# Squaring a block's last chunk earlier on ScalarE, and adding the squares one projection tile later on TensorE

**Profile.** The page is one execution under the profiler, slowest core; times in us unless marked ns, Lnnn a source line. Parts: engine busy times, 40 slices in busy tenths (PEclk is TensorE's granted clock), DMA queues, the critical chain, the costliest instruction groups (busy, mean ns, idle before and its releaser), DMA issues.

```text
span 865.0 us, 13737 instructions
## 1 busy us (share of the span) xinstructions
PE 724.8 (84%) x4972; PEld 424.9 (49%) x4972; DVE 685.6 (79%) x1272; ACT 537.3 (62%) x1065; POOL 300.2 (35%) x285
## 2 busy tenths in 40 slices
PE   1257879989899799798997957666699999999997
PEld 0146556665575566655755733222244444444443
DVE  5486988979979889799788788799887577875761
ACT  3675657757857677677576642455666676676651
POOL 6002221202203213022022141367776556566540
PEclk9988989989999999999999986889899999999999
DMA  8202310110121101101111141300000000010011
GB/s 326 71 6 58 80 26 26 50 28 24 52 49 50 28 25 50 27 25 51 27 42 35 50 144 55 121 0 2 0 1 1 1 1 0 1 49 1 1 73 73
DMA packets 16419, 37.46 MB, mean 43 GB/s; under 512 B 3616, under 2 KB 3808, under 8 KB 15328
## 3 DMA queue, kind: packets, MB, share of 16 engines
q1 hardware_dynamic: 16352, 36.59, 14.3%
HBM read 27.41 MB, written 9.18 MB: 42 GB/s over the span
## 4 chain that ended last, share of the span: by engine, by line
PE 59%; DVE 17%; ACT 11%; issue 10%; POOL 2%; DVEq 0%; ACTq 0%; DMA 0%; POOLq 0%
PE pA L328 8%; PE pA L329 7%; PE pA L330 7%; PE f_pQ L1334 7%; PE f_pQ L1335 7%; PE f_pD L1346 4%; PE f_pD L1347 4%; PE f_pD L1348 4%; PE pY L399 3%; PE pS L407 3%; DVE late L945 2%; DVE xs L928 2%; POOL late L768 1%; ACT decay L592 1%; ACT L592 1%
## 5 line engine op out<-in xcount | busy, mean ns | idle before, releaser
L328 PE MATMUL pA<-m_xt_h,early_w_in_h 128*128 128x259 f16 x576 | 167.7, 291 | 39.4 <-DVE early_w_in_l L1085 23.2
L329 PE MATMUL pA<-m_xt_l,early_w_in_h 128*128 128x259 f16 x576 | 166.4, 289 | 0.0
L330 PE MATMUL pA<-m_xt_h,early_w_in_l 128*128 128x259 f16 x576 | 166.3, 289 | 0.0
L1453 POOL TENSOR_TENSOR f_parts_a<-f_parts_a,f_parts_b 128x512 f32<-128x512 f32 x88 | 114.9, 1305 | 118.5 <-DVE f_parts_b L1520 118.5
L768 POOL TENSOR_TENSOR late<-late 128x256 f32<-128x256 f32 (+2 forms) x96 | 69.8, 727 | 191.8 <-ACT late L617 186.7
L880 DVE SCALAR_TENSOR_TENSOR acc<-raw,conv_w,acc 128x256 f32<-128x256 f32 x216 | 108.6, 539 | 23.9 <-ACT raw L550 21.5
L1520 DVE SCALAR_TENSOR_TENSOR f_parts_a<-f_pQ,early_gsc,f_parts_a 128x512 f32<-128x512 f32 x88 | 65.8, 747 | 50.1 <-ACT f_parts_a L1380 40.9
L1380 ACT ACTIVATE f_parts_a<-f_pQ,early_gsc 128x512 f32<-128x512 f32 x88 | 60.4, 687 | 71.7 <-PE f_pQ L1335 71.1
L1334 PE MATMUL f_pQ<-early_w_in_l,early_word 128*128 128x512 f16 x176 | 71.9, 409 | 30.1 <-DVE f_parts_b L1520 14.2
L328 PEld LDWEIGHTS pA<-m_xt_h,early_w_in_h 128*128 128x128 f16 x576 | 60.0, 104 | 71.2 <-DVE early_w_in_l L1085 23.6
L548 ACT ACTIVATE acc<-pA,conv_b,conv_w 128x256 f32<-128x256 f32 x72 | 40.5, 563 | 50.2 <-PE pA L330 48.6
(11 more groups left out here) (215 smaller groups left out, 1565.1 us busy)
## 6 DMA issues: line engine op xcount, KB each, us to landing
late<-in_w_in SPq DMA_DIRECT2D x4, 1152.0 KB, 14.2
early_reused<-in_u SPq DMA_DIRECT2D x8, 512.0 KB, 3.7
seg_r<-seg_scratch SPq DMA_DIRECT2D x16, 256.0 KB, 5.1
late<-in_u SPq DMA_DIRECT2D x8, 512.0 KB, 3.9
x_scratch<-late SPq DMA_DIRECT2D x8, 512.0 KB, 2.7
out<-f_o SPq DMA_DIRECT2D x3, 1024.0 KB, 4.3
decay<-in_w_out SPq DMA_DIRECT2D x1, 2048.0 KB, 9.2
early_w_in_h<-x_scratch SPq DMA_DIRECT2D x2, 1024.0 KB, 6.0
```

Source lines behind the costliest of these rows:

```text
L328: nc.tensor.matmul(out, a_h, b_h, start=start, stop=False)
L329: nc.tensor.matmul(out, a_h, b_l, start=False, stop=False)
L330: return nc.tensor.matmul(out, a_l, b_h, start=False, stop=stop)
L1453: pool.tensor_tensor(a, a, part_b[:, gu, G % 2, :], ALU.add).then_inc(s_c, 1)
```

**Old kernel.**

- time, median of 3 runs: 866.32 us (865.42 to 868.95)
- profiled execution: 866.77 us, span 865.0 us
- mean granted clock: 0.947
- TensorE busy: 724.8 us (84%)
- VectorE busy: 685.6 us (79%)
- ScalarE busy: 537.3 us (62%)
- GpSimd busy: 300.2 us (35%)
- chain that ended last: TensorE 59%, VectorE 17%, ScalarE 11%, issue 10%

**Task.**

```python
zxbcdt = u @ W_in.T                      # 1024 z, 1024 x, 64 B, 64 C, 16 dt
xBC = silu(conv_b + sum(xp[:, w:w + l, :] * conv_w[:, w] for w in range(4)))
y = _chunked_ssd(x, dt, A, Bm, Cm)       # chunks of 64 rows, a state carried from chunk to chunk
y = y + x * D[None, None, :, None]
y = y.reshape(b, l, D_INNER)
y = y * silu(z)
y = y * rsqrt(mean(y * y, axis=-1, keepdims=True) + EPS) * norm_w
return y @ W_out.T
```

**Modification.** In the list of ScalarE the square of chunk 3 moves up in each step that has a next block: from behind the eviction of tile 6 to directly behind that of gate tile 10. On TensorE tile 7 (`third[:1]`) moves ahead of the square sums. The last step, without a next block, has the same order as before.

```diff
@@ tensor, step
             if proj:
                 tile(s + 1, first[1])
                 next_state(s, par, 3)
-                for k in [first[2]] + second:
+                for k in [first[2]] + second + third[:1]:
                     tile(s + 1, k)
             else:
                 head()
             square_sums(s, proj)
             if proj:
-                for k in third + IN_TAIL[0:3]:
+                for k in third[1:] + IN_TAIL[0:3]:
                     tile(s + 1, k)
@@ scalar, step
                 gate_in(s + 1, other, 10 - NCONV)
+            squares(s, par, 3)
+            if proj:
                 silu(s + 1, other, 0)
                 conv_in(s + 1, 5)
                 state(s, 3)
                 silu(s + 1, other, 2)
                 conv_in(s + 1, 6)
-            squares(s, par, 3)
-            if proj:
                 silu(s + 1, other, 3)
                 gate_in(s + 1, other, 11 - NCONV)
                 conv_in(s + 1, 7)
```

**Outcome.** The edit saved 3.4% of the run time.

The changed kernel takes 837.93 us (median of 4 runs, 836.73 to 838.49) against 866.82 us beside it: ratio 0.9663, 95% interval 0.964 to 0.9686.

The account below looks back on a forecast made before the run. VectorE was taken as the limit: TensorE could gain 3.7 + 1.7 - 1.2 = 4.2 us a block, VectorE allowed 3.2. Seven blocks give 22 us, less 2 for later waits: 846 us, 8 in 10 between 839 and 855.

Parts of the forecast that it names:

- The mechanism: Mixer's block loop: square at 348.1, GpSimd's adding ends near 350.6, before TensorE finishes its tiles at 351.2; its wait goes.
- a smaller wait: TensorE, tile put ahead of the sums: its bank's copy ends about 353.0, tiles end 351.8, so about 1.2 us stay idle.
- the fall of the clock: TensorE right behind the idle time: granted clock 0.57 for 4 us, costing about 1.7 us more a block.
- VectorE as the limit: VectorE's rsqrt chain cannot start earlier; waits behind it give back 4.3 us together; normalisation 2.9 to 3.6 us earlier, say 3.2.
- TensorE's own sum: TensorE per block: 3.7 us wait plus 1.7 clock less 1.2 new idle time, 4.2 us at most.
- one block for seven: Mixer loop: seven blocks have the change, each taken at 3.2 us, 22 us in all.
- the 2 us taken off: Deduction from the 22 us gain for waits that form later in the block, giving 846 us.
- The way to slower: Two conv evictions 0.6 us later push each block, freed time lost in other waits: 7 x 0.6 us, 870 us; slower 0.02.

**Why the prediction was wrong in size, and what made the kernel faster.**

**The cause.** The kernel gained 29 us, where 20 were forecast (846 us, range 839 to 855). Seven times in the mixer's loop TensorE stood idle for 3.7 us ahead of the square sums, and behind each of these waits it ran at half clock (granted clock 0.50) for some microseconds. TensorE waited for GpSimd, GpSimd for ScalarE's square, and ScalarE had the square ready to run (its input was there at 346.24, the gate copy was through at 348.07) but 4.2 us further down its list, at 352.30. Directly behind the gate copy it runs at once, and the wait is gone: the idle time of TensorE ahead of the sums in six blocks fell from 22.0 us to 0.0. With that one move alone, TensorE's order left as it was, the kernel took 836.21 us, as fast as the full change (837.93); with TensorE's half alone it took 842.65. With the wait left as it was, but TensorE kept busy in it by products without use, it took 853.81 us: some 12 of the 29 us are the clock's, and the other 17, by difference, the wait's, less the smaller waits that replace it.

**What held.** The mechanism did: the adding ends before TensorE comes to the sums, a smaller wait for ScalarE's copy ahead of tile 7 (the projection tile that the change moves) takes its place (1.2 us forecast, 1.12 measured; the forecast had TensorE through with its tiles at 351.2, where the trace has 351.33, which gives 1.1), and the fall of the clock goes as well (0.57 over 4 us behind the wait before, 1.00 after).

**Step that failed: VectorE as the limit.** The prediction had TensorE's gain at 4.2 us a block, then said that VectorE limits it, as its inverse-root chain could not start earlier and only 4.3 us of waits lay behind it, and came down to 3.2. Measured it is 3.80 in the later blocks (57.95 to 54.15 us). VectorE is not the limit: it ends its convolutions and then waits 1.39 us for TensorE. With the sums back ahead of tile 7, and only the square moved, the block became 0.36 us shorter still, and that wait shrank by as much: VectorE had the time to give. The chain's start, which the prediction took as fixed or some tenths later, moved as well: in the full change it lies 0.70 us earlier in its block (46.04 us behind the dt copy that opens the block, 46.74 before), as the 0.42 us wait is gone and the convolutions ahead of the chain took less time. The gain does not hang on it: with TensorE's tile moved alone the chain started where it had before (46.72), and the block still became 3.0 us shorter and the kernel 23 us faster. The 0.42 us of wait ahead of a chain say that VectorE was nearly as late as TensorE there; they do not say that it is late where the two meet next, after 4.3 us of waits.

**Step that failed: a loss left out of TensorE's own sum.** It was 3.68 + 1.7 - 1.2 = 4.2 us, and one term was missing. Two of ScalarE's copies that TensorE waits for now stand behind the square, and TensorE's wait for the first of them grew from 0.19 to 0.71 us. That 0.5 us was in the forecast only as a later arrival at the second wait, not as a loss. With 3.68 removed, 1.7 of clock regained, 1.12 and 0.52 put in, and 0.1 for shorter sums (0.61 to 0.50) the account gives 3.8, the measured gain. The forecast's own numbers, with that delay of 0.6 as a loss and no limit by VectorE, give 3.6 a block.

**Step that failed: one block for seven.** The forecast took its waits from 150 us on, behind the first of the seven (it ended at 120.73), and its clock from one block. That block is typical of the later five, but behind the first wait the clock read 0.76 over 14 us and behind the second 0.77 over 12 us, against 0.84 over 11 us. From square sums to square sums the first two intervals shrank by 5.4 and 4.6 us (59.56 and 58.80 to 54.14 and 54.16), not by 3.8. That is 2.4 us of what the forecast missed. Why the clock stayed low longer there was not tried.

**Step that failed: the 2 us taken off** for new waits later in the block. None formed: counted from the dt copy that opens a block, VectorE's instructions stand within 0.02 us of where they stood before, for the next 40 us. The gain was 8.6 us above the forecast: 7 x 0.6 from the limit put on the wrong engine, 2.4 from the first two blocks, 2 from this deduction. That these add up is in part luck. The interval to the last square sums, which holds the fall of the clock behind the seventh wait but no such wait, shrank by 1.95 us and not by 3.8, and in the profiled executions the stretch behind them, mostly the FFN, took 1.5 us less, which nothing in the change explains.

**The way to slower** that was named, two evictions 0.6 us later in each block, did appear as 0.5 us of wait, against 3.68 us of wait removed.

The page "TensorE: Matmul & The Clock Gate" of the Trainium skill, section "HAM oscillation — how this bites in real kernels", describes the same loss, a tensor engine that goes to half rate again in each round of a loop through a wait between bursts of products. By it the first products behind each such wait run at half rate, and the traces agree: before, the granted clock read 0.50 from 357 to 359 us, behind a wait that ended at 355.01, and 1.00 again from 361.

**What to carry to other kernels.**

Where one engine waits for a chain over two others, look at the first link's place in its own engine's list: an operation whose input is ready can stand microseconds behind unrelated evictions, and moving it costs those evictions only its own length (here 0.6 us against 3.7). Price an idle time of TensorE with the clock behind it: here 3.7 us of wait cost 1.7 to over 3 us more, and with a tile in it, which left two pieces of about 1 us, the clock stayed at 1.00. Before an engine is called the limit, follow it to the point where the engines next meet, and see which of them waits there.

**What the runs showed that was not expected.**

VectorE's two convolutions of tiles 5 and 6 (six operations) took 3.22 us before and 2.46 after, and what GpSimd did meanwhile fits both numbers: before, its adding ran at 353.07 to 354.96, within them (352.02 to 355.24); after, it had ended 2 us earlier. Two small operations of the dt part, beside which the adding now runs, took longer instead: L901 went from 0.34 to 0.70 us and L902 from 0.68 to 0.89. The other runs give the same picture: 3.21 us with only TensorE's tile moved, where the adding runs beside the six operations, and 2.46 us with only the square moved, where it does not. That the overlap is the cause was not tried by itself.

```profile
L880 DVE SCALAR_TENSOR_TENSOR acc<-raw,conv_w,acc 128x256 f32<-128x256 f32 x6 | 3.2, 602 | 0.0
```

```profile
L880 DVE SCALAR_TENSOR_TENSOR acc<-raw,conv_w,acc 128x256 f32<-128x256 f32 x6 | 2.5, 477 | 0.0
```

These are the group of the six operations before and after, 602 and 477 ns each. The page "SBUF — State Buffer" of the Trainium skill, section "Who interferes with whom", says that a VectorE instruction with two inputs in SBUF contends with a GpSimd instruction that reads SBUF, since its second input comes through a read interface that both share; the convolution has two such inputs, and the rows agree. It did not set the block's length here, as VectorE had 1.39 us to spare.
